# Four-head graph attention: the fourth head's row is added by TensorE instead of GpSimd

**Trace summary.** One profiled execution on the slowest core, in us unless ns is written; L12 is line 12 of the kernel. 1 busy time (PEld: TensorE's weight loads), 2 busy tenths in 40 slices (PEclk: granted clock), 3 DMA queues, 4 the chain that ended last, 5 costly groups with the idle time before them and its releaser, 6 DMA issues.

```text
span 6109.5 us, 70270 instructions
## 1 busy us (share of the span) xinstructions
PE 4932.3 (81%) x23497; PEld 2951.4 (48%) x23497; DVE 3794.6 (62%) x7229; ACT 1630.4 (27%) x2765; POOL 3155.8 (52%) x2151
## 2 busy tenths in 40 slices
PE   5766666656889898989668979777766999999999
PEld 3444444434445575557566656673223333222266
DVE  6797668876676602130234520699996998777744
ACT  2111111112112201220122222127772002666521
POOL 5678888888888888888877877002220000000000
PEclk8878777777999998999877879889998999999999
DMA  7776666665444595559798866884433011222200
GB/s 191 153 143 137 122 128 122 129 96 63 6 11 18 18 125 33 16 7 125 83 191 89 90 51 72 175 174 121 112 102 74 29 29 28 82 81 82 79 11 28
DMA packets 558594, 523.44 MB, mean 86 GB/s; under 512 B 263641, under 2 KB 489874, under 8 KB 557159
## 3 DMA queue, kind: packets, MB, share of 16 engines
q1 hardware_dynamic: 295560, 427.91, 31.5%
q0 software_dynamic: 261696, 90.13, 23.7%
q10 hardware_dynamic: 1028, 1.52, 0.1%
HBM read 365.58 MB, written 153.75 MB: 85 GB/s over the span
## 4 chain that ended last, share of the span: by engine, by line
PE 52%; DVE 18%; issue 9%; SPq 7%; DMA 7%; POOL 6%; ACT 1%; DVEq 0%; ACTq 0%; POOLq 0%; PEldq 0%
SPq L188 6%; PE PS L2390 6%; PE PS L1448 6%; PE PS L1057 6%; PE PS L2227 5%; PE PS L1029 5%; DVE WORK L2031 4%; DVE MXS L2268 4%; PE PS L1754 3%; PE PS L1040 3%; DVE XT L545 3%; POOL sums L822 3%; DVE ROWS L545 2%; DMA WORK<-x_table,WORK 2%; PE PS L1254 2%
## 5 line engine op out<-in xcount | busy, mean ns | idle before, releaser
L760 POOL DMA_INDIRECT pairs<-PAIR_CNT,PAIR_IDX x1364 | 2150.1, 1576 | 491.2 <-issue 453.4
L545 DVE SCALAR_TENSOR_TENSOR XT<-PS,ROWS 128x1024 f32<-128x1024 f32 (+1 forms) x704 | 694.0, 1050 | 160.1 <-PE PS L515 159.7
L822 POOL DMA_INDIRECT sums<-WORK,XT x340 | 531.2, 1562 | 169.3 <-issue 100.8
L2461 DVE SCALAR_TENSOR_TENSOR WORK<-WORK 125x1000 f32<-125x1000 f32 x400 | 462.3, 1197 | 151.1 <-ACT WORK L2429 150.4
L632 PE MATMUL PS<-WORK,IDENT 125*125 125x256 f32 x680 | 277.3, 497 | 272.7 <-DMA WORK<-x_table,WORK 272.4
L2227 PE MATMUL PS<-ROWS 32*125 32x500 f32 x3200 | 451.0, 633 | 28.9 <-DVE MXS L2268 19.3
L2268 DVE TENSOR_REDUCE MXS<-PS 125x4 f32<-125x2000 f32 x200 | 438.9, 2236 | 24.1 <-PE PS L2248 20.0
L2019 POOL TENSOR_TENSOR WORK<-WORK,ROWS 125x500 f32<-125x500 f32 x100 | 126.0, 1260 | 630.8 <-ACT WORK L1983 630.8
L2429 ACT ACTIVATE WORK<-PS 125x1000 f32<-125x1000 f32 x400 | 380.0, 1002 | 237.8 <-PE PS L2378 237.8
L675 ACT ACTIVATE WORK<-PS 125x256 f32<-125x256 f32 x340 | 131.0, 385 | 1155.0 <-PE PS L632 1155.0
L515 PE MATMUL PS<-ROWS 128*128 128x512 bf16 x768 | 265.6, 471 | 212.0 <-DVE XT L545 154.3
(11 more groups left out here) (338 smaller groups left out, 8134.3 us busy)
## 6 DMA issues: line engine op xcount, KB each, us to landing
WORK<-pairs SPq DMA_DIRECT2D x400, 218.8 KB
pairs<-ROWS SPq DMA_DIRECT2D x75, 976.6 KB, 7.4
WORK<-pairs SPq DMA_DIRECT2D x48, 1093.8 KB
WORK<-pairs SPq DMA_DIRECT2D x80, 546.9 KB
pairs<-PAIR_CNT,PAIR_IDX POOLq DMA_INDIRECT x1364
WORK<-pairs SPq DMA_DIRECT2D x40, 382.8 KB
XT<-pairs SPq DMA_DIRECT2D x12, 1093.8 KB
mask_t<-ROWS SPq DMA_DIRECT2D x40, 273.4 KB
```

Of the source, the lines that this page charges most:

```text
L545: dve.scalar_tensor_tensor(junk[:, slot:slot + width // SUPER, :].rearrange("p a n -> p (a n)"), PS[:, bank + (0 if both else h):bank + (2 ...
L760: pool.indirect_dma_start(table, bass.IndirectOffsetOnAxis(idx[:, n:n + 1], 0), cnt[:, n:n + 1], None, compute_op=ALU.add).then_inc(sem(do ...
L822: pool.indirect_dma_start(sums[c], bass.IndirectOffsetOnAxis(SROW[:, k:k + 1], 0), SUMMED[:, k % 8, :], None, compute_op=ALU.add).then_inc ...
L2461: dve.scalar_tensor_tensor(E3[q % 8], E3[q % 8], 1.0, A3[n % 4][0:P].unsqueeze(1).to_broadcast([P, 2, CH]), ALU.min, ALU.mult).then_inc(se ...
```

**Old kernel.**

- time, median of 3: 6144.87 us (6138.69 to 6146.96)
- profiled execution, span: 6109.5 us
- VectorE, whole span: 3794.6 us busy, 62%
- TensorE, whole span: 4932.3 us busy, 81%
- four-head stage, first to last score: 4129.5 to 4576.7 us

**Computes.**

```python
h = (x_flat @ W_gat).reshape(M, HEADS, NUM_EXPERTS)          # HEADS = 4
a_src = (h * att_src).sum(-1)
a_dst = (h * att_dst).sum(-1)
e = jax.nn.leaky_relu(a_src[src] + a_dst[dst], negative_slope=0.2)
e_max = jax.ops.segment_max(e, dst, num_segments=M)
ee = jnp.exp(e - e_max[dst])
denom = jax.ops.segment_sum(ee, dst, num_segments=M)
alpha = ee / (denom[dst] + 1e-16)
msg = h[src] * alpha[:, :, None]
agg = jax.ops.segment_sum(msg, dst, num_segments=M).reshape(M, HEADS * NUM_EXPERTS) + b_gat
```

**Modification.** GpSimd's addition is taken out. ScalarE's ReLU goes into a buffer of 126 partitions whose last one holds the fourth head's second row, and one fp32 matmul by `ADD_ROW` (an identity with a row of ones below it) puts the sum into one of two PSUM banks, from which ScalarE takes the exponential. That row is turned once by TensorE, stored, and loaded by DMA for each chunk, so that seven rows are spread per chunk instead of eight; a row is copied one unit after it is spread instead of three.

```diff
 def shifts_dve(dve, s, heads):
+            if heads == 4:
+                st.go(dve.tensor_scalar(ADD_ROW, IDENT[0:P + 1, 0:P], IDENT[0:P + 1, P:P + 1], None, ALU.add))
...
-        J_ROWS, ROW_LAG = 8, 3
+        J_ROWS, ROW_LAG = 7, 1
+        RECT = [ROWS[:, 7, k * CH:(k + 1) * CH] for k in range(4)]
...
+        def l2j_row3(sp, c):
+            for k in range(2):
+                sp.dma_start(RECT[c % 2 * 2 + k][P:P + 1, :], row3[:, c * CH:(c + 1) * CH]
+                             ).then_inc(sem(f"l2j_row3_{c % 2}"), 16)
 def l2j_sp(sp):
+            sp.wait_ge(sem("l2j_kept3"), 1)
+            sp.dma_start(row3[0].rearrange("(t p) -> t p", p=P), TURNED3).then_inc(sem("l2j_stored3"), 16)
+            sp.wait_ge(sem("l2j_stored3"), 16)
+            l2j_row3(sp, 0)
+            l2j_row3(sp, 1)
             for n in range(3, NC * T):
+                if n >= T and n % T == 5 and n // T + 1 < NC:
+                    sp.wait_ge(sem("l2j_added"), T * (n // T))
+                    l2j_row3(sp, n // T + 1)
...
 def l2j_pe(pe):
+            def add(n):
+                c, t = n // T, n % T
+                if t == 0:
+                    pe.wait_ge(sem(f"l2j_row3_{c % 2}"), 32 * (c // 2 + 1))
+                pe.wait_ge(sem("l2j_rect"), n + 1)
+                if n >= 2:
+                    pe.wait_ge(sem("l2j_exp"), 4 * (n - 2) + 4)
+                pe.matmul(PS[0:P, FOURTH_BANKS[n % 2], 0:CH], ADD_ROW, rect_of(n)[0:P + 1], start=True, stop=True
+                          ).then_inc(sem("l2j_added"), 1)
+            pe.transpose(PS[0:T, BACK_BANK, 0:P], GAT[4][:, :, 3], IDENT[0:P, 0:P]).then_inc(sem("l2j_turned3"), 1)
             for r in range(J_ROWS):
                 row(r)
             count(0)
+            add(0)
             for n in range(NC * T):
                 if n + 1 < NC * T:
                     count(n + 1)
+                    add(n + 1)
...
 def l2j_act(act):
             def rectify(n):
-                if n >= 3:
-                    act.wait_ge(sem("l2j_used"), n - 2)
+                if n >= 2:
+                    act.wait_ge(sem("l2j_added"), n - 1)
                 act.wait_ge(sem("l2j_row"), J_ROWS * (c + 1))
-                act.activation(J_E[n % 3][:, 3, :], ROWS[0:P, 3, c * CH:(c + 1) * CH], ACT.Relu,
+                act.activation(rect_of(n)[0:P], ROWS[0:P, 3, c * CH:(c + 1) * CH], ACT.Relu,
                                bias=GAT[2][:, t, 3:4]).then_inc(sem("l2j_rect"), 1)
...
                     if h == 3:
-                        act.wait_ge(sem("l2j_fourth"), n + 1)
+                        act.wait_ge(sem("l2j_added"), n + 1)
+                        if n >= 3:
+                            act.wait_ge(sem("l2j_used"), n - 2)
...
-                    act.activation(J_E[n % 3][:, h, :], J_E[n % 3][:, h, :], ACT.Exp, bias=GAT[6][:, t, h:h + 1]
-                                   ).then_inc(sem("l2j_exp"), 1)
+                    act.activation(J_E[n % 3][:, h, :],
+                                   PS[0:P, FOURTH_BANKS[n % 2], 0:CH] if h == 3 else J_E[n % 3][:, h, :],
+                                   ACT.Exp, bias=GAT[6][:, t, h:h + 1]).then_inc(sem("l2j_exp"), 1)
...
-        def l2j_pool(pool):
-            for n in range(NC * T):
-                c = n // T
-                pool.wait_ge(sem("l2j_rect"), n + 1)
-                pool.tensor_tensor(J_E[n % 3][:, 3, :], J_E[n % 3][:, 3, :], ROWS[0:P, 7, c * CH:(c + 1) * CH], ALU.add
-                                   ).then_inc(sem("l2j_fourth"), 1)
```

More of the change, by code:

```diff
@@ L1713, in nbmax_dve @@
             stage_end(dve)
+        ADD_ROW = WORK[0:P + 1, 20 * CH:20 * CH + P]
         def shifts_dve(dve, s, heads):
@@ L1890, in build, with rect_of @@
         J_OUT = flat(WORK, 18 * CH, CH)
-        COUNT_BANKS, OUT_BANKS, BACK_BANK, ROW_BANK = (0, 1), (2, 3), 4, 5
-        J_ROWS, ROW_LAG = 8, 3
+        COUNT_BANKS, OUT_BANKS, BACK_BANK, ROW_BANK, FOURTH_BANKS = (0, 1), (2, 3), 4, 5, (6, 7)
+        J_ROWS, ROW_LAG = 7, 1
+        row3 = dram("row3", [1, N])
+        TURNED3 = flat(WORK, 19 * CH, P)[0:T]
+        RECT = [ROWS[:, 7, k * CH:(k + 1) * CH] for k in range(4)]
+        def rect_of(n):
+            return RECT[n // T % 2 * 2 + n % 2]
         def row_at(n):
@@ L1915, in l2j_sp, with row_bank @@
             stage_end(sp)
+        def row_bank(r):
+            return ROW_BANK + (r % 3 if r < J_ROWS else 0)
         def l2j_pe(pe):
@@ L1945, in row @@
             def row(r):
-                if r >= 3:
+                if r >= J_ROWS:
+                    pe.wait_ge(sem("l2j_row"), r)
+                elif r >= 3:
                     pe.wait_ge(sem("l2j_row"), r - 2)
-                spread_row(pe, shift_rows(4), row_of(r), ROW_BANK + r % 3).then_inc(sem("l2j_spread"), 1)
+                spread_row(pe, shift_rows(4), row_of(r), row_bank(r)).then_inc(sem("l2j_spread"), 1)
+            def add(n):
[8 more added lines that the diff above has]
+            pe.transpose(PS[0:T, BACK_BANK, 0:P], GAT[4][:, :, 3], IDENT[0:P, 0:P]).then_inc(sem("l2j_turned3"), 1)
             for r in range(J_ROWS):
@@ L1987, in row @@
                 act.wait_ge(sem("l2j_spread"), r + 1)
-                keep_row(act, shift_rows(4), row_of(r), ROW_BANK + r % 3).then_inc(sem("l2j_row"), 1)
+                keep_row(act, shift_rows(4), row_of(r), row_bank(r)).then_inc(sem("l2j_row"), 1)
+            act.wait_ge(sem("l2j_turned3"), 1)
+            act.activation(TURNED3, PS[0:T, BACK_BANK, 0:P], ACT.Copy).then_inc(sem("l2j_kept3"), 1)
             for r in range(J_ROWS):
@@ L2610, in _ @@
             pairs_pool(pool)
-            l2j_pool(pool)
         @block.scalar
```

**Effect.** New time over old: 0.9927, so faster.

| | before | after |
|---|---|---|
| time, median of 4 | 6145.91 us (6138.69 to 6152.45) | 6097.87 us (6090.52 to 6110.42) |
| span of the profiled execution | 6109.5 us | 6094.6 us |

The ratio is 0.9927, 95% interval 0.9911 to 0.9943: 48.0 us faster by the medians, 45 us by the ratio, 35 to 55 us by the interval.

The account below looks back on a forecast made before the run. VectorE was taken to bound the four-head stage, busy 90.00 of 90.00 us. The sum was 6144.9 - 42 (scores) - 1 (row less) + 2 (TensorE late), about 6104 us; range 6094 to 6122.

Parts of the forecast that it names:

- the main term: Four-head stage, VectorE: without GpSimd's addition the first score falls to about 727 ns; (867 - 727) ns x 300 = 42 us saved.
- just under VectorE: Four-head stage: TensorE with the added matmul needs 3.96 us per unit on average, 4.63 with a row, against VectorE's 4.10.
- A unit without a row: TensorE in the four-head stage: values 0.97, counts 1.78 and the added matmul about 0.85 us per unit.
- The rival feared: Four-head stage: in-order TensorE waits about 0.7 us per unit, its unit 4.65 us, time 6158 us; slower given 0.04.
- The shorter way to the first product: Before the stage's first score: one spread row less saves 0.9 us, entered as 1 us in the sum.
- the 2 us taken off for units in which TensorE is late: Four-head stage: 2 us of the gain lost to units where TensorE is late, with buffers two units deep.

**Why the prediction was right.**

It forecast 6104 us, 41 us less than before; measured were 6097.87 us, 48.0 us less, with an interval of 35 to 55 us.

The main cause is that GpSimd's addition no longer runs while VectorE makes its scores. In each of the stage's 100 units VectorE, busy there for 90.00 of 90 us before, makes three scores and then one product. The prediction read the cause off one unit: of three equal scores the first took 1140 ns and the others 726, and the first was the one that began before the addition had ended. Beside the changed kernel the same additions, into a tile that nobody reads, brought the first score back to 1142 ns, the mean from 735 to 865 ns, and the whole time to 0.9997 of the kernel before (0.9984 to 1.001). With the addition left out of the kernel before, and nothing put in its place, the time fell to 0.9926 of it (0.9904 to 0.9948).

That it is the overlap, and not the work, is shown by the kernel before with ScalarE's ReLU, which the addition waits for, placed two exponentials earlier: the addition then falls beside the product, and the time came to 0.9945 (0.9929 to 0.9962) with the addition still on GpSimd. The product reads one operand from PSUM, the scores read both tiles from SBUF. The Trainium skill says of this, in "SBUF — State Buffer", section "SBUF: two separate sides", that VectorE and GpSimd share a pair of ports as an exclusive lock, which a VectorE operation with two SBUF inputs takes against a GpSimd operation that reads SBUF, and that the one that comes second "fully blocks". The trace agrees: the held-up score ended 0.54 us after the addition's end in the kernel before (4358.38 + 1.14 less 4357.73 + 1.25) and again with the additions put back (4374.76 + 1.14 less 4374.11 + 1.25). An undisturbed score takes 0.73 us, so most of it was done only after the addition had ended. A block and a mere slowing can be told apart by a longer overlap, which the kernel before has in the first units of the stage (start us, duration us; then these two scores by source line, min/median/max ns):

```profile
4136.69 2.38 DVE L2031 SCALAR_TENSOR_TENSOR WORK<-ROWS,GAT 125x500 f32<-125x500 f32 x2
4136.99 1.54 POOL L2019 TENSOR_TENSOR WORK<-WORK,ROWS 125x500 f32<-125x500 f32 x1 [1.38 <-ACT WORK L1983]
```

```profile
L2031 DVE SCALAR_TENSOR_TENSOR WORK<-ROWS,GAT x2: 733/1229/1725, 4136.7 to 4137.3; 125x500 f32<-125x500 f32 x2
```

Here the second score lay beside the addition for 1.19 us instead of 0.60, took 1725 ns, and still ended 0.54 us after the addition's end (4136.69 + 2.38 less 4136.99 + 1.54). All 99 held-up scores of that trace ended 0.53 to 0.54 us after it, whatever the overlap: a block, and not a shared pace. It held the other way too: this addition began inside the first score and took 1.54 us instead of 1.25. That the product goes free because of its PSUM operand was not tried by itself: the runs show that it does go free.

The size of the main term held: 42 us were forecast from 300 scores at 867 less 727 ns, with a unit of 4.10 us; the unit is 4.10 us, and without waits the 99 units from the first product to the last fell from 445.0 to 404.5 us, 40.5 us. That a difference of durations gave this was in part luck: with the addition left out of the kernel before, the 99 units were as short (403.6 us without waits), but the scores' mean was 816 ns, from which the same sum would give 15 us.

TensorE was rightly put just under VectorE. A unit without a row was forecast at 0.97 + 1.78 + 0.85 = 3.60 us and takes 3.68; its busy share in the stage went from 65.5 of 90 us to 80.64 of 82. It holds VectorE up in no unit of the even stretches. The rival feared, that TensorE would wait 0.7 us per unit for the rectified row or the exponentials, did not come: TensorE's idle time before the added matmuls is 0.0 us. The shorter way to the first product, put at 1 us for the row less, came to 1.8 us (20.8 to 19.0).

The term that was mis-sized is the 2 us taken off for units in which TensorE is late. VectorE's waits came to 6.6 us, and most of that is not the added matmul's: without any added matmul the kernel before, relieved of the addition, waited 4.4 us at the same place. What makes up the other 2.2 us was not separated. The waits come from a 2.4 MB load for the next stage, issued at the 20th of the 100 units into the queue that also brings the blocks of counts. With that load issued in four parts, the waits fell to 0.5 us and the 99 units from 411.1 to 404.4 us. Before the change TensorE's counts waited 1.81 us for a block after the same load, and VectorE, slower then, had no wait from it.

What is open is the rest between the 35.7 us that the traces find in this stage, waits included, and the 48.0 us of the medians. The interval of the ratio begins at 35 us, and 16 runs of the unchanged kernel on one chip spread over 30 us, so the runs do not say that there is anything to explain.

**What to carry to other kernels.**

When equal operations of the busiest engine have unequal durations, look for what else runs during the long ones: here one line of GpSimd, an engine idle for most of the stage, cost VectorE about 0.42 us in each of 100 units. Moving such work in time, beside the product that reads PSUM, gave the same pace as moving it to another engine (404.6 against 404.5 us for the 99 units without waits), with one digit of code. A loop that has become 9% faster should also be checked for loads whose delay it used to hide, and here TensorE, busy for 80.64 of 82 us, would by these rows soon bound a further gain on VectorE.

**What was not expected of the hardware.**

TensorE's granted clock fell while the engine waited 4.92 us for a block: it was 0.80 over the 5 us in which TensorE was busy 0.21 us, and 0.50, 1.2 GHz, in the next 4 us, where four matmuls of the counts took 3.70 us in place of 1.94. So the late block cost VectorE more than TensorE's wait: 5.81 us, with the slower counts on the way to it.

The durations of VectorE's instructions are no measure of its pace. With the load in four parts the scores have a mean of 869 ns and the products 2367 ns, the scores as long as with GpSimd beside them and the products longer, and yet the products start 4.10 us apart (4379.70, 4383.80): each instruction overlaps more with its neighbours. Why the durations differ between these executions stays open. The start-to-start distance told the kernels apart, the mean duration would not have.
